# A two-layer transformer kernel: another order of work in the first attention block

### Which function is being tuned?

```python
# layer 0
mod = silu(condition) @ Wada + bada
sh_a, sc_a, gt_a, sh_m, sc_m, gt_m = split(mod, 6)
xm = (layernorm(x) * g1 + be1) * (1 + sc_a) + sh_a
q, k, v = split_heads(xm @ Wqkv)                    # 16 heads of 16
x = x + gt_a * (softmax(causal(q @ k.T * scale)) @ v @ Wproj + bproj)
xm = (layernorm(x) * g2 + be2) * (1 + sc_m) + sh_m
x = x + gt_m * (gelu(xm @ W1 + b1) @ W2 + b2)
# layer 1
scale, shift = split(cond @ w_adaln1.T + b_adaln1, 2)
normed = layernorm(x) * (1 + scale) + shift
x = x + attention(normed, key_padding_mask) @ wo.T + bo
scale, shift = split(cond @ w_adaln2.T + b_adaln2, 2)
x = x + gelu((layernorm(x) * (1 + scale) + shift) @ w1.T + b1) @ w2.T + b2
```

### What was edited?

Step 0's attention gets lists of its own on TensorE and VectorE. On TensorE the first scores come directly behind the values, ahead of the conditioning matmuls; the probability transposes of tile t+1 come ahead of the projection of tile t; and the transposes of block 1's normalised input come behind the second projection and not behind the third. On VectorE the MLP table and the gates come behind the first two shifts, layer 1's tables are given to ScalarE, the row sums of tile 1 come ahead of shift 4, and the modulation of block 1's input comes ahead of the third divide. ScalarE makes those tables behind its eighth exponential, rounds W1 behind the first two exponentials, and rounds block 1's input ahead of the last `widen`. The spread reciprocals of block 0 go to another PSUM bank than the projection, so the two no longer wait for each other.

```diff
+        def recip_bank(n):
+            return (bank_l[0] if n == 0 else bank_o[0])[:, D:2 * D]
...
# TensorE: spread_recips, project
-                if t > 0:
+                if n == 0:
+                    pe.wait_ge(tables_ready, 3)
+                elif t > 0:
                     wait(pe, *proj_read(n, t))
...
             def project(n, l, t):
                 first_use(wproj_loaded[l])
+                if n == t == 0:
+                    pe.wait_ge(gates_ready, 2)
+                elif n == 0:
+                    wait(pe, *proj_read(n, t))
                 wait(pe, attnT_ready, NT * n + t + 1)
...
# TensorE
+            def first_attention():
+                scores(0, 0, 0, 0)
+                mods_m0_and_gates()
+                scores(0, 0, 0, 1)
+                mods_l1_and_fold()
+
+                def transposes(t):
+                    probs_transposes(0, 2 * t)
+                    probs_transposes(0, 2 * t + 1)
+
+                def product(t):
+                    pv(0, t)
+                    spread_recips(0, t)
+
+                transposes(0)
+                scores(0, 0, 0, 2)
+                product(0)
+                transposes(1)
+                project(0, 0, 0)
+                scores(0, 0, 0, 3)
+                product(1)
+                transposes(2)
+                project(0, 0, 1)
+                transposes_a(1, after_step=0)
+                product(2)
+                transposes(3)
+                project(0, 0, 2)
+                product(3)
+                project(0, 0, 3)
...
                 if st.attn:
                     n, l, b = st.attn
                     qkv(n, l, st.mlp)
                     if n == 0:
-                        mods_m0_and_gates()
                         pe.wait_ge(zeroed, 1)
+                        first_attention()
+                        return
...
# VectorE
+            def first_attention():
+                table_m0_and_gates()
+                row_sums(0, 0)
+                recips(0, 0)
+                shift(0, 2)
+                shift(0, 3)
+                fold()
+                divide(0, 0)
+                row_sums(0, 1)
+                recips(0, 1)
+                shift(0, 4)
+                shift(0, 5)
+                add_projection(0, 0, 0, 0)
+                tile_stats_m(0, 0)
+                divide(0, 1)
+                shift(0, 6)
+                shift(0, 7)
+                row_sums(0, 2)
+                recips(0, 2)
+                add_projection(0, 0, 0, 1)
+                tile_stats_m(0, 1)
+                modulate_a(1, 0, 1)
+                divide(0, 2)
+                row_sums(0, 3)
+                recips(0, 3)
+                rest(1, hi_done_a, lo_done_a)
+                add_projection(0, 0, 0, 2)
+                tile_stats_m(0, 2)
+                variances_m(0, 0)
+                divide(0, 3)
+                add_projection(0, 0, 0, 3)
+                tile_stats_m(0, 3)
+                variances_m(0, 1)
...
-                if n == 0:
-                    table_m0_and_gates()
                 shift(n, 0)
                 shift(n, 1)
                 values(n, 2)
                 values(n, 3)
                 if n == 0:
-                    tables_l1_and_fold()
+                    first_attention()
+                    return
...
# ScalarE
+            def tables_l1():
+                act.wait_ge(mods_done, 3)
+                act.wait_ge(setup_dve, 6)
+                for norm, sh in enumerate(("sh1_1", "sh2_1")):
+                    for k in range(KT):
+                        sc_ps = bank_l[1][:, (2 * norm * KT + k) * NSEQ:(2 * norm * KT + k + 1) * NSEQ]
+                        sh_ps = bank_l[1][:, ((2 * norm + 1) * KT + k) * NSEQ:((2 * norm + 1) * KT + k + 1) * NSEQ]
+                        act.activation(mod_mul[:, 1, norm, k, :], sc_ps, ACT.Identity, bias=col1[:, 4 + 2 * norm + k:5 + 2 * norm + k])
+                        i = act.activation(mod_add[:, 1, norm, k, :], sh_ps, ACT.Identity, bias=col(sh, k))
+                i.then_inc(tables1_ready, 1)
...
-                if n == 0:
-                    weights_hi(stage_w1[0], w1, w1_loaded[0], w1_hi[0])
                 exps(n, 0)
                 exps(n, 1)
                 if n == 0:
+                    weights_hi(stage_w1[0], w1, w1_loaded[0], w1_hi[0])
                     w2_rounded(0)
...
                     if g == 2:
                         exps(n, 6)
                         exps(n, 7)
+                        if n == 0:
+                            tables_l1()
...
+                if n == 0:
+                    modulated_hi(1, mod_add_a, hi_done_a)
                 widen(n, 3)
```

More of the change, by code:

```diff
@@ L169, in build @@
         bank_o = [ctx.enter_context(nc.psum_tensor(f"bank_o{i}", [P, 512], F32)) for i in range(2)]
-        attn_num, recipT = bank_o[1][:, 0:D], bank_o[0][:, D:2 * D]
+        attn_num = bank_o[1][:, 0:D]
         bank_l = [ctx.enter_context(nc.psum_tensor(f"bank_l{i}", [P, 512], F32)) for i in range(2)]
@@ L186, in build @@
         tables_ready, gates_ready = sem("tables_ready"), sem("gates_ready")
+        tables1_ready = sem("tables1_ready")
         gates_stored, x_stored = sem("gates_stored"), sem("x_stored")
@@ L439, in spread_recips @@
                 wait(pe, spread_ready, NT * n + t)
-                if t > 0:
+                if n == 0:
+                    pe.wait_ge(tables_ready, 3)
+                elif t > 0:
                     wait(pe, *proj_read(n, t))
-                elif n > 0:
+                else:
                     wait(pe, *proj_read(n - 1, NT))
                     wait(pe, gelu_done, MC * (n - 1) + 3)
-                else:
-                    pe.wait_ge(gates_ready, 2)
                 for s in range(2):
-                    mm = pe.transpose(recipT[:, s * P:(s + 1) * P], wide[:, s * H // 2:(s + 1) * H // 2, :].rearrange("p h d -> p (h d)"), ident[:, :])
+                    mm = pe.transpose(recip_bank(n)[:, s * P:(s + 1) * P], wide[:, s * H // 2:(s + 1) * H // 2, :].rearrange("p h d -> p (h d)"), ident[:, :])
                 mm.then_inc(spread_done, 1)
@@ L558, in _ @@
             keep_busy(bank_l[1], cond, 10)
+            def first_attention():
[24 more added lines that the diff above has]
+                project(0, 0, 3)
             def step(st):
                 if st.mlp and st.mlp[0] == 0:
-                    pe.wait_ge(tables_ready, 4)
+                    pe.wait_ge(tables_ready, 3)
+                    pe.wait_ge(tables1_ready, 1)
                 if st.attn:
@@ L581, in step @@
                 scores(n, l, b, 0)
-                if n == 0:
-                    mods_l1_and_fold()
                 if st.mlp:
@@ L842, in table_m0_and_gates, with fold @@
                     dve.tensor_tensor(gates[:, g, :], bank_o[0][0:NSEQ, g * D:(g + 1) * D], bada_gates[:, g, :], ALU.add).then_inc(gates_ready, 1)
[L844 to L852, removed]
+            def fold():
                 dve.wait_ge(fold_done, 1)
@@ L884, in step @@
                 if n == 1:
-                    dve.wait_ge(tables_ready, 4)
+                    dve.wait_ge(tables_ready, 3)
+                    dve.wait_ge(tables1_ready, 1)
                 if st.mlp:
@@ L996, in read_spread @@
                 wait(act, attnT_ready, NT * n + t)
-                act.activation(spread[:, :, :].rearrange("p a (s q) -> p s a q", s=2), recipT.rearrange("p (s a q) -> p s a q", s=2, a=2), ACT.Copy).then_inc(spread_ready, 1)
+                act.activation(spread[:, :, :].rearrange("p a (s q) -> p s a q", s=2), recip_bank(n).rearrange("p (s a q) -> p s a q", s=2, a=2), ACT.Copy).then_inc(spread_ready, 1)
             def load_gelu():
@@ L1130, in step @@
                 read_probsT(n, 7)
-                read_spread(n, 3)
-                if st.nxt:
+                if n == 0:
+                    read_spread(n, 3)
+                if n > 0:
+                    read_spread(n, 3)
+                if st.nxt and n > 0:
                     modulated_hi(st.nxt[0], mod_add_a, hi_done_a)
@@ L1208, in step @@
                 if n == NB:
-                    pool.wait_ge(tables_ready, 4)
+                    pool.wait_ge(tables_ready, 3)
                 if st.mlp:
```

### What does the profiler show before the change?

The page is one execution under the profiler, slowest core; times in us unless marked ns, Lnnn a source line. Parts: engine busy times, 40 slices in busy tenths (PEclk is TensorE's granted clock), DMA queues, the critical chain, the costliest instruction groups (busy, mean ns, idle before and its releaser), DMA issues.

```text
span 849.4 us, 20026 instructions
## 1 busy us (share of the span) xinstructions
PE 819.8 (97%) x7572; PEld 707.9 (83%) x7572; DVE 683.2 (80%) x1590; ACT 518.2 (61%) x964; POOL 399.8 (47%) x434
## 2 busy tenths in 40 slices
PE   8869999999999999999898999999999999999998
PEld 7757888988888898888787879898888979898887
DVE  6767888897979889797888968888787888788750
ACT  3524847567484756648476484747658484765833
POOL 3511755638274563827538281432616153251624
PEclk9968999999999999999999999999999999999999
DMA  9401013030301203030120301001010100100000
GB/s 313 122 1 51 1 32 108 2 100 2 100 2 37 65 2 100 2 100 2 60 70 2 103 1 54 1 3 53 3 54 2 54 2 2 53 2 26 2 26 25
DMA packets 32975, 36.87 MB, mean 43 GB/s; under 512 B 2224, under 2 KB 30640, under 8 KB 32880
## 3 DMA queue, kind: packets, MB, share of 16 engines
q1 hardware_dynamic: 32880, 35.60, 14.3%
HBM read 27.08 MB, written 8.52 MB: 42 GB/s over the span
## 4 chain that ended last, share of the span: by engine, by line
PE 74%; DVE 11%; ACT 6%; issue 5%; POOL 3%; DMA 1%; POOLq 0%; SPq 0%; ACTq 0%; DVEq 0%
PE bank_l L513 18%; PE bank_l L363 7%; PE bank_t L363 7%; PE bank_o L468 6%; PE bank_t L433 5%; PE bank_s L363 5%; PE bank_s L420 5%; PE bank_o L461 4%; PE bank_o L363 4%; PE bank_o L448 3%; ACT hid_full L1007 2%; DVE row_max L756 2%; PE bank_l L493 2%; POOL hid_lo L1187 2%; PE bank_s L415 2%
## 5 line engine op out<-in xcount | busy, mean ns | idle before, releaser
L1187 POOL TENSOR_TENSOR hid_lo<-hid_full,hid_hi 128x512 fp32r<-128x512 f32 x128 | 162.6, 1296 | 78.2 <-ACT hid_hi L1019 78.1
L513 PE MATMUL bank_l<-w_hi,hid_hi 128*128 128x256 f32 x480 | 142.4, 297 | 0.0
L513 PE MATMUL bank_l<-w_lo,hid_hi 128*128 128x256 f32 x480 | 133.0, 277 | 0.0
L513 PE MATMUL bank_l<-w_hi,hid_lo 128*128 128x256 f32 x480 | 133.0, 277 | 0.0
L982 ACT ACTIVATE probs<-probs 128x512 f32<-128x512 f32 x128 | 75.3, 626 | 47.5 <-DVE probs L759 47.3
L987 ACT ACTIVATE probsT<-bank_t 128x512 f32<-128x512 f32 x128 | 69.8, 598 | 52.9 <-PE bank_t L433 52.9
L756 DVE TENSOR_REDUCE row_max<-bank_s 128x8 f32<-128x512 f32 x128 | 87.7, 685 | 11.3 <-PE bank_s L420 9.8
L759 DVE TENSOR_TENSOR probs<-bank_s,row_max 128x512 f32<-128x512 f32 x128 | 88.5, 692 | 4.4
L513 PEld LDWEIGHTS bank_l<-w_hi,hid_hi 128*128 128x128 f32 x480 | 90.3, 188 | 1.8
L513 PEld LDWEIGHTS bank_l<-w_lo,hid_hi 128*128 128x128 f32 x480 | 90.7, 189 | 0.0
L513 PEld LDWEIGHTS bank_l<-w_hi,hid_lo 128*128 128x128 f32 x480 | 90.1, 188 | 0.0
(11 more groups left out here) (155 smaller groups left out, 2050.2 us busy)
## 6 DMA issues: line engine op xcount, KB each, us to landing
x_in<-in_x SPq DMA_DIRECT2D x8, 512.0 KB, 6.6
gate_a<-gate_table SPq DMA_DIRECT2D x16, 256.0 KB, 4.1
gate_m<-gate_table SPq DMA_DIRECT2D x16, 256.0 KB, 5.2
between_layers<-x_attn SPq DMA_DIRECT2D x8, 512.0 KB, 5.8
x_in<-between_layers SPq DMA_DIRECT2D x8, 512.0 KB, 5.1
out<-x_attn SPq DMA_DIRECT2D x7, 512.0 KB, 3.3
stage<-in_w SPq DMA_DIRECT2D x2, 1024.0 KB, 10.3
early<-in_wada SPq DMA_DIRECT2D x1, 1024.0 KB, 8.4
```

The costliest lines, as they stand in the source:

```text
L513: mm = pe.matmul(bank[:, 0:D], hid[x][:, c, t * P:(t + 1) * P], w2[w][:, c, :], start=(c == x == w == 0), stop=(c == MC - 1 and x == 1))
L1187: pool.tensor_tensor(hid[1][:, c, :], hid_full[:, c % 4, :], hid[0][:, c, :].bitcast(F32), ALU.subtract).then_inc(hid_lo_done, 1)
```

### What were the times without the change?

| what | value |
|---|---|
| time, median of 3 | 849.9 us |
| the profiled execution's own time | 851.32 us |
| its span in the profile | 849.4 us |
| mean granted TensorE clock | 0.988 of full speed |
| busy: TensorE, VectorE, ScalarE, GpSimd | 97%, 80%, 61%, 47% |

### What was predicted before the run?

The prediction took a serial chain through all engines, from the values' end (25.60 us) to block 1's first matmul (71.37 us), as the bound where the change acts; 849.9 - 5.6 = 844.3 us, range 840.8 to 848.2.

### Did it help?

The kernel now needs 0.53% less time.

The changed kernel took 845.62 us (median of 20 runs, 842.48 to 850.83) against 849.88 us (median of 20 runs) for the kernel before. The ratio is 0.9947, with a 95% interval of 0.9933 to 0.996: 4.3 us less at the medians, inside the predicted range of 840.8 to 848.2 us and 1.3 us above the predicted 844.3 us.

What follows compares the result with a forecast made beforehand.

Steps and rivals of the forecast that it cites:

- a shorter tail: Second projection (54.41 us) to block 1's start (71.37 us): with transposes ahead, projections overlap the next tile's copies; block 1 begins 5.8 us sooner.
- The front gives its gain back: Block 0's shifts: first two some 3.5 us sooner, shift 3 about 2.3 us sooner, shift 7 ending about where it did.
- ScalarE's tables: In block 0's tail: some 2 us of tables, with the rounding of block 1's input, hold up two copies, eating part of the gain.
- Block 1's start: End of block 0's tail: block 1 begins near 65.5 us, 5.8 us sooner than the 71.37 us before.
- Behind the block nothing changed: From block 1's first matmul to the end: TensorE works almost without a gap, so nothing changes and the gain is kept.

### Why was the prediction right, and what it missed?

The prediction was that the first block's attention is a serial chain through all engines, that the gain comes from a shorter tail (second projection to block 1's start), that the front ahead of it gives back what it gains, and that nothing behind the block changes: 844.3 us. It came out at 845.6 us, against 849.9 us before. (The sum takes off 5.6 us, where its own start of block 1, 65.5 us instead of 71.37 us, gives 5.9; that changes nothing here.)

Two things are needed to follow why. In the traces the two parts are divided at the end of the last shift, which is the subtraction of the row maxima from the last scores: the front goes from the first scores (in the kernel before, from the end of the values) to there, the tail from there to block 1's first matmul. And one SBUF-to-SBUF copy on VectorE, which widens tile 0's reciprocals from 16 to 256 columns, took 0.75 us before the change and over 6 us in each trace after it. It is called the long copy below.

**The main cause is the new order of the probability transposes and of block 1's input.** With both put back into the old order, and the copy made by ScalarE, the kernel took 850.02 us (ratio to the kernel before 1.0002, 0.9979 to 1.0025); with the new order and the same copy on ScalarE it took 843.79 us (0.9926, 0.9903 to 0.9948). That is 6.2 us for the order of these two things. All the rest of the change, the scores ahead of the conditioning matmuls, the tables on ScalarE and the earlier sums and divide of tile 1, is worth nothing clear of noise on its own: the kernel that has all of it, and the old order of these two, is as fast as the kernel before by the ratio, and 1.15 us faster by the medians on the same chip (851.17 us). Whether the new order would gain as much without it was not tried.

**How it gains.** Two moves share it. With only the transposes back behind the projections (and the copy on ScalarE) the kernel took 846.96 us (0.9947, 0.9924 to 0.997). By the ratios the earlier transposes are worth some 1.8 us and the earlier input of block 1 some 4.7 us. By the medians against the kernel before on the same chip it is 3.5 and 2.7 us, and in the traces, from the first scores to block 1's first matmul, 38.3 us (26.01 to 64.31) with both, 41.6 us with the late transposes (25.33 to 66.89) and 43.8 us with both in the old order (25.79 to 69.61), so 3.3 us for the transposes and 2.3 us for the input. All three have both pay, though the 1.8 us is within the intervals; which is the larger is not settled.

The traces also show where each of the two pays. The prediction put the whole gain into the tail, and against the kernel before that is right: the front takes 26.1 us with both moves and 25.1 us before, the tail 12.2 us and 20.1 us. But it is not what each move does. With both put back, front and tail take 28.5 and 15.4 us, with the transposes alone put back 29.0 and 12.5 us. So the rest of the change shifts work from the tail into the front, the earlier transposes take it back out of the front, and the earlier input of block 1 shortens the tail further. There, in the trace of the old order, block 1's transposes (1.51 us) and modulation (2.5 us, 65.89 to 68.37) stand on the chain ahead of the last divide. These are traces of one execution each.

**The front gives its gain back: right within 1 us, without the long copy.** The prediction had the fourth of the eight shifts end 2.3 us sooner and the last about where it did. In the kernel whose only difference is that ScalarE makes the copy, the fourth ends at 37.52 us instead of 40.31 us, and the last at 52.12 us, 26.1 us behind the first scores at 26.01 us; in the kernel before it ended at 50.67 us, 25.1 us behind the end of the values at 25.60 us. In the changed kernel's first trace, with the long copy, it ended at 59.36 us. The tail is short in both: 12.2 us (52.12 to 64.31) and 12.0 us (59.36 to 71.31), instead of 20.1 us (50.67 to 70.81) before. ScalarE's tables also behave as forecast: in the changed kernel they stand on the chain from 59.93 to 61.66 us, 1.7 us against the estimated 2.

**Block 1's start: right only without the long copy.** The prediction had 65.5 us, for the first product on the chain (71.37 us before). In the changed kernel's traces block 1's first matmul began at 71.31, 71.56 and 69.48 us (70.81 us before); in the kernel whose only difference is that ScalarE widens tile 0's reciprocals it began at 64.31 us, 64.66 us on the chain.

**The term that was mis-sized is that copy.** The prediction does not name it, so it stood in the sum at the 0.75 us that it took before the change; it took 6.30, 6.98 and 6.31 us in the three traces after it. The change brings VectorE to it 6.4 us sooner (34.12 us instead of 40.51 us) while GpSimd is still making the weight remainders, and the later rounding of W1 on ScalarE makes that work one unbroken stretch, from 30.90 to 40.26 us, where there had been a gap of 2.44 us. The copy ends 0.15 to 0.16 us behind the end of a GpSimd instruction in all three (40.42 behind 40.26 us in the first, 42.02 behind 41.87 us in the second). With GpSimd's remainder of W2 moved to a later place, and nothing else, it ended 0.16 us behind the remainder of W1, took 1.71 us, and block 1 began at 65.01 us. That GpSimd's work sets the copy's length is thus shown by an edit to GpSimd's list alone. The 0.75 us before the change was such a wait too: the copy came 0.13 us behind the start of a short GpSimd instruction (40.38 to 41.10 us) and ended at 41.26 us. How long it takes with GpSimd idle no run shows. The Trainium skill, page "SBUF — State Buffer", section "Who interferes with whom", has it that VectorE's copies may run in a mode that needs a port pair shared with GpSimd, and that the one that comes second is blocked wholly; the traces agree, with 6.30 us for a copy that ended in 0.75 us behind a shorter GpSimd instruction. By the same section a reduction never contends on this chip; here the row maximum took 0.63 us with GpSimd at work, against a median of 0.68 us.

**What stays open.** The long copy costs the traced executions up to 7 us (span 849.0 us against 841.9 us without it), but the medians only 845.25 - 843.79 = 1.5 us. A traced execution of the changed kernel was the longest of its series both times that there was a series: spans of 849.0 and 849.3 us, where the others had 840.7 to 845.3 and 840.6 to 845.8 us, and the kernel with the copy on ScalarE had 840.8 to 845.5 us. So most executions of the changed kernel seem not to pay for a long copy in full. Either the copy is shorter in them, or they hide it otherwise; no trace here shows the copy in one of them. The predicted 844.3 us is near the median of 845.6 us, then, but block 1's start was never seen near 65.5 us in the changed kernel itself. Read from its trace alone, the change would have looked like nothing: a span of 849.0 us against 849.4 us.

**Behind the block nothing changed: right.** From block 1's first product on the chain to the end it is 777.3 us (849.0 - 71.66) in place of 778.0 us (849.4 - 71.37). Of the 0.7 us, 0.6 us is that first product, 2.80 us in place of 3.44 us. The granted clock in the stretch ahead of it was 0.86 and not 0.65, but that is not shown to be the reason: with the old order put back the product also took 2.80 us, behind a stretch with 0.64.

### What carries over to other kernels?

In a first block, before the pipeline is full, the lists of the engines form one chain: put what releases another engine (the next tile's transposes, the next block's input) ahead of what only ends a tile. When an engine reaches an instruction sooner, look at what its neighbours do at that new time: an SBUF copy on VectorE that had waited for one short instruction of GpSimd, 0.75 us in all, took 6.3 to 7 us in the midst of GpSimd's setup work, and ScalarE did it in 0.42 us. And compare medians of many executions beside the trace, since the traced one can be the odd one.

### What was not expected of the hardware?

The held-up copy, the one that widens tile 0's reciprocals on VectorE, did not get in between GpSimd's weight remainders. In the first trace of the changed kernel GpSimd ran four of them, of 2.3 to 2.4 us each, back to back; the copy, ready at 34.12 us, passed the two boundaries that followed, at 35.63 and 37.94 us, and ended behind the last remainder. In the second trace it waited for a fifth instruction, which began at 41.16 us where the fourth ended, and ended only behind that one. A run of instructions does not always hold a copy to its end, though. Before the change the copy ended at 41.26 us, 0.16 us behind an instruction (40.38 to 41.10 us) on which the next one followed without a gap (41.06 us). A later copy of the first trace of the changed kernel got in likewise:

```profile
491.31 2.39 POOL L1263 TENSOR_TENSOR w_lo<-stage,w_hi 128x1024 fp32r<-128x1024 f32 x1
...
492.81 1.04 DVE L814 COPY wide<-recip 128x256 f32<-128x256 f32 x1
...
493.65 1.35 POOL L1270 TENSOR_TENSOR hid_lo<-hid_full,hid_hi 128x512 fp32r<-128x512 f32 x1
```

It ended at 493.85 us, 0.15 us behind the remainder's end at 493.70 us, although `hid_lo` followed at once. What makes a boundary passable is open.

The profile puts the whole wait down as busy time of VectorE (6.28 of 6.30 us in that stretch), with no idle time and no releaser:

```profile
34.10:40.40 6.30, 2.80 (x22) 2.40 (x20) 6.28 (x2) 1.09 (x2) 6.17 (x3) 1.00 0.68 152
```

TensorE is busy 2.80 us of the same 6.30 us, and ScalarE 1.09 us. No wait is listed, so it has to be found otherwise: by an instruction that is much longer than the others of its line (the 16 copies have a median of 0.96 us), or by comparing its end with the ends of GpSimd's instructions. The second finds more. All 16 copies of this trace end 0.15 to 0.16 us behind one, so the 0.96 us holds a wait too.
